# Mamba scan: the output added to the residual inside the scan, one tensor into the second normalization, and another order on ScalarE

### What is the reference?

```python
def _mamba3(x, in_proj, conv_w, conv_b, A_log, dt_bias, D, norm_w, out_proj):
    ...
    yg = y.reshape(b, l, D_INNER) * jax.nn.silu(z)
    yn = yg * jax.lax.rsqrt(jnp.mean(yg * yg, -1, keepdims=True) + EPS) * norm_w
    return yn @ out_proj
h_f = _mamba3(x, ...)                       # fwd weights
h_b = _mamba3(x[:, ::-1, :], ...)[:, ::-1, :]   # bwd weights
return h_f + h_b
...
t = t + _L1_attn_ref(_ln_t(t), ...)   # the Mamba layer
t = t + _L1_ffn_ref(_ln_t(t), ...)    # the spectral layer
```

### What does the change do?

ScalarE's copy of the output out of bank D becomes an addition on VectorE: it reads bank D and the residual's chunk (`old`), which SyncE has loaded, and SyncE stores the sum over the residual's chunk. The addition stands last in VectorE's half, behind the taps of the coming chunk. On ScalarE the second pair of squares moves behind the second tanh and the last two groups of exponentials. The second normalization loads one tensor and no longer adds or stores a sum. TensorE's and GpSimd's lists in the scan are unchanged.

```diff
@@ mamba_scan, scalar
-                def result(it, d, t, S):
-                    S["omm"].now(act, it, 1)
-                    S["stored"].before(act, it, 16)
-                    dst = t["ob"][:] if d == 0 else t["ob"][:, :, ::-1]
-                    act.activation(dst, t["D"][:].rearrange("p (b n) -> p b n", b=B), ACT.Copy).then_inc(S["ob"].sem, 1)
-                    S["ob"].now(act, it, 1)
-                    act.dma_start(ov[d][:, :, chunk(it, d), :], t["ob"][:]).then_inc(S["stored"].sem, 16)
...
                     if back:
                         run(squares, back, 0)
-                        run(squares, back, 1)
                     if front:
                         run(z_tanh, front, 1)
                         run(decays, front, 2)
                         run(decays, front, 3)
                     if back:
+                        run(squares, back, 1)
                         run(norms, back)
...
                     if coming:
                         run(raws, coming, (0, 1))
-                    if back:
-                        run(result, back)
                     if coming:
                         run(raws, coming, (2,))
@@ mamba_scan, vector
+                def result(it, d, t, S):
+                    S["omm"].now(v, it, 1)
+                    S["old"].now(v, it, 16)
+                    S["stored"].before(v, it, 16)
+                    dst, old = (t[n][:] if d == 0 else t[n][:, :, ::-1] for n in ("ob", "old"))
+                    v.tensor_tensor(dst, t["D"][:].rearrange("p (b n) -> p b n", b=B), old, ALU.add
+                                    ).then_inc(S["ob"].sem, 1)
...
                     if coming:
                         run(taps, coming, (0, 1))
+                    if back:
+                        run(result, back)
@@ mamba_scan, sync
+                def store(it, d, t, S):
+                    S["ob"].now(sp, it, 1)
+                    hold(sp, passed_sp)
+                    sp.dma_start(tv[:, :, chunk(it, d), :], t["ob"][:]).then_inc(S["stored"].sem, 16)
+
+                def total_in(it, d, t, S):
+
+                    S["ob"].before(sp, it, 1)
+                    D[1 - d]["sig"]["stored"].before(sp, it, 16)
+                    hold(sp, passed_sp)
+                    sp.dma_start(t["old"][:], tv[:, :, chunk(it, d), :]).then_inc(S["old"].sem, 16)
+
+                def half(back, rows, coming):
+                    run(total_in, back)
+                    if rows:
+                        run(rows_in, rows)
+                    if coming:
+                        run(chunk_in, coming)
+                    run(store, back)
@@ program
-    layer_norm(nc, sems, "ln1", [t0], None, hn1, g["c_mean"])
+    layer_norm(nc, sems, "ln1", tok, hn1, g["c_mean"])
     release(nc, sems)
-    mamba(nc, sems, g, hn1, (hf, hb))
+    mamba(nc, sems, g, hn1, tok)
     release(nc, sems)
-    layer_norm(nc, sems, "ln2", [t0, hf, hb], t1, hn2, g["c_mean"])
-    spectral(nc, sems, g, hn2, t1, out)
+    layer_norm(nc, sems, "ln2", tok, hn2, g["c_mean"])
+    spectral(nc, sems, g, hn2, tok, out)
```

More of the change, by code:

```diff
@@ L86, in release, with layer_norm @@
     sems.clear()
-def layer_norm(nc, sems, name, addends, total, out, c_mean):
+def layer_norm(nc, sems, name, src, out, c_mean):
     s = Scope(nc, sems, name)
-    na = len(addends)
     G, ITER = 4, TILES // 8
@@ L98, in layer_norm @@
         eps = s.sb("eps", [P, 1])
-        x = s.sb("x", [P, 2, na, G, BANK])
+        x = s.sb("x", [P, 2, G, BANK])
         xc = s.sb("xc", [P, 2, G, BANK])
@@ L105, in layer_norm @@
         var = s.ps("var", [P, G, BANK])
-        loaded, stored, sum_stored = ([s.sem(f"{n}{k}") for k in range(2)] for n in ("loaded", "stored", "sum_stored"))
-        w_in, summed, mean_done, centred, squared, var_done, logged, rooted, normed, eps_set = (
-            s.sem(n) for n in ("w_in", "summed", "mean_done", "centred", "squared", "var_done", "logged", "rooted",
+        loaded, stored = ([s.sem(f"{n}{k}") for k in range(2)] for n in ("loaded", "stored"))
+        w_in, mean_done, centred, squared, var_done, logged, rooted, normed, eps_set = (
+            s.sem(n) for n in ("w_in", "mean_done", "centred", "squared", "var_done", "logged", "rooted",
                                "normed", "eps_set"))
-        views = [a.rearrange("p (t n) -> p t n", n=G * BANK) for a in addends]
-        out_v = out.rearrange("p (t n) -> p t n", n=G * BANK)
-        tot_v = total.rearrange("p (t n) -> p t n", n=G * BANK) if total is not None else None
+        src_v, out_v = (a.rearrange("p (t n) -> p t n", n=G * BANK) for a in (src, out))
         flat = lambda ap: ap.rearrange("p g n -> p (g n)")
@@ L122, in _ @@
                         sp.wait_ge(centred, i * (2 * G) + (k + 1) * G)
[L123 to L126, removed]
+                        sp.dma_start(flat(x[:, k]), src_v[:, i * 2 + k, :]).then_inc(loaded[k], 16)
             @block.vector
@@ L134, in centre @@
                 def centre(i, k):
[L136 to L142, removed]
+                    v.wait_ge(loaded[k], i * 16 + 16)
                     for t in range(G):
                         v.wait_ge(mean_done, (i * 2 + k) * G + t + 1)
-                        v.tensor_tensor(xc[:, k, t], x[:, k, 0, t], mean[:, t], ALU.subtract).then_inc(centred, 1)
+                        v.tensor_tensor(xc[:, k, t], x[:, k, t], mean[:, t], ALU.subtract).then_inc(centred, 1)
                 def scale(i, k):
@@ L168, in _ @@
                     for k in range(2):
-                        pe.wait_ge(loaded[k], i * (16 * na) + 16 * na)
+                        pe.wait_ge(loaded[k], i * 16 + 16)
                         for t in range(G):
-                            if na > 1:
-                                pe.wait_ge(summed, (i * 2 + k) * ((na - 1) * G) + (na - 2) * G + t + 1)
                             pe.wait_ge(centred, (i * 2 + k) * G + t + 1 + G)
-                            pe.matmul(mean[:, t], mean_w[:], x[:, k, 0, t], start=True, stop=True
+                            pe.matmul(mean[:, t], mean_w[:], x[:, k, t], start=True, stop=True
                                       ).then_inc(mean_done, 1)
@@ L183, in _ @@
                     act.sem_inc(stored[k], 16)
-                    act.sem_inc(sum_stored[k], 16)
                 act.wait_ge(eps_set, 1)
@@ L190, in _ @@
                             act.activation(sq[:, t], xc[:, k, t], ACT.Square).then_inc(squared, 1)
-                        if total is not None:
-                            act.dma_start(tot_v[:, i * 2 + k, :], flat(x[:, k, 0])).then_inc(sum_stored[k], 16)
                         for t in range(G):
@@ L204, in _ @@
                     act.wait_ge(stored[k], 16 * (ITER + 1))
-                    if total is not None:
-                        act.wait_ge(sum_stored[k], 16 * (ITER + 1))
 PW = IMG + 2
@@ L840, in mamba_constants, with mamba @@
             "c_causal": np.tile(np.where(r[:, None] > r[None, :], MASK1, 0.0).astype(np.float32), (1, NH))}
-def mamba(nc, sems, g, hn, outs):
+def mamba(nc, sems, g, hn, total):
     s = Scope(nc, sems, "mb")
@@ L852, in mamba @@
         mamba_steps(nc, sems, g, hn, step)
-        mamba_scan(nc, sems, g, hn, step, outs)
+        mamba_scan(nc, sems, g, hn, step, total)
 def mamba_steps(nc, sems, g, hn, st):
@@ L1003, in _, with mamba_scan @@
                              ).then_inc(row_low, 1)
-def mamba_scan(nc, sems, g, hn, st, outs):
+def mamba_scan(nc, sems, g, hn, st, total):
     s = Scope(nc, sems, "mm")
@@ L1012, in mamba_scan @@
                gmm=1, w=4, xtmm=2, btmm=1, bt=1, xd=2, xdd=2, yomm=1, ydmm=2, y=2, yadd=2, gate=2, stmm=1, stmp=1,
-               st=1, sq=4, rs1=1, rs=1, yn=4, ytmm=2, yta=2, omm=1, ob=1, stored=16)
-    FROM = dict(scalar="evac thz lexp th bt sq yn yta ob stored", vector="taps zs silu w xd y yadd st",
+               st=1, sq=4, rs1=1, rs=1, yn=4, ytmm=2, yta=2, omm=1, ob=1, old=16, stored=16)
+    FROM = dict(scalar="evac thz lexp th bt sq yn yta", vector="taps zs silu w xd y yadd st ob",
                 tensor="proj zmm lmm gmm xtmm btmm yomm ydmm stmm ytmm omm", gpsimd="xc halo xdd gate stmp rs1 rs",
-                sync="xin rin")
+                sync="xin rin old stored")
     with s.stack:
@@ L1033, in mamba_scan @@
                 ("bt", [P, B, DS]), ("state", [P, H2, DI]), ("stmp", [P, H2, DI]), ("zs", [P, B, DI]),
-                ("y", [P, B, DI]), ("yn", [P, B, DI]), ("yt", [P, 2, B, CH]), ("ob", [P, B, CH]),
+                ("y", [P, B, DI]), ("yn", [P, B, DI]), ("yt", [P, 2, B, CH]), ("ob", [P, B, CH]), ("old", [P, B, CH]),
                 ("ssq", [P, B]), ("rs", [P, B]))}
@@ L1047, in mamba_scan @@
         hv = hn.rearrange("p (b c n) -> p b c n", b=B, n=CH)
-        ov = [o.rearrange("p (b c n) -> p b c n", b=B, n=CH) for o in outs]
+        tv = total.rearrange("p (b c n) -> p b c n", b=B, n=CH)
         DMAS = 3 + 2 * 6
@@ L1093, in _, with chunk_in @@
                 credits(sp, "sync")
```

(42 more changed lines are left out.)

### What did one profiled run look like?

How to read it: one execution, slowest core, us unless ns; L and a number is a source line. 1 busy time by engine, 2 the same in 40 slices (tenths; PEclk the granted TensorE clock), 3 DMA queues, 4 the chain that set the end, 5 groups by cost and what they waited for, 6 DMA issues and landing times. The chain is left out here.

```text
span 5141.2 us, 110710 instructions
## 1 busy us (share of the span) xinstructions
PE 4316.0 (84%) x41669; PEld 3024.6 (59%) x41852; DVE 2832.1 (55%) x4230; ACT 2336.0 (45%) x5020; POOL 889.7 (17%) x902
## 2 busy tenths in 40 slices
PE   7999967888866588888888886515999999999979
PEld 6777722222225466666666664213878787878865
DVE  2111065665421588888888885522655555645534
ACT  1111013554553477777777774402544444544420
POOL 2110012112000343444444341010000000000000
PEclk9999967998986799999999997657988898979879
DMA  1000011111123100000000003776333333333368
GB/s 51 29 33 16 12 40 50 38 38 50 50 83 125 27 28 28 26 26 28 28 27 26 28 26 142 272 112 215 78 82 76 87 82 82 82 81 81 78 140 234
DMA packets 350732, 364.06 MB, mean 71 GB/s; under 512 B 162160, under 2 KB 297456, under 8 KB 336432
## 3 DMA queue, kind: packets, MB, share of 16 engines
q1 hardware_dynamic: 290896, 236.78, 16.8%
q0 software_dynamic: 12480, 55.32, 4.4%
q10 hardware_dynamic: 47040, 67.12, 3.5%
HBM read 214.85 MB, written 139.98 MB: 69 GB/s over the span
## 5 line engine op out<-in xcount | busy, mean ns | idle before, releaser
L2177 DVE COPY cv_gm<-cv_pf 128x512 f32<-128x512 f32 x1024 | 666.0, 686 | 423.9 <-PE cv_pf L2097 423.0
L2213 ACT ACTIVATE cv_gm<-cv_pf 128x512 f32<-128x512 f32 x1024 | 564.6, 597 | 511.3 <-PE cv_pf L2097 510.0
L2097 PE MATMUL cv_pf<-cv_ph,st_mt 64*128 64x128 f32 x8192 | 634.0, 299 | 46.0 <-issue 43.8
L2097 PEld LDWEIGHTS cv_pf<-cv_ph,st_mt 64*128 64x128 f32 x8192 | 559.1, 207 | 165.5 <-issue 98.2
L2118 PE MATMUL cv_py<-cv_gm,cv_ux 128*32 128x128 f32 x16384 | 615.8, 296 | 1.5 <-ACT cv_gm L2213 0.3
L1478 DVE SCALAR_TENSOR_TENSOR mm_acc<-mm_raw,mm_cw,mm_acc 128x512 f32<-128x512 f32 x576 | 436.6, 798 | 111.9 <-ACT mm_acc L1378 107.1
L2118 PEld LDWEIGHTS cv_py<-cv_gm,cv_ux 128*32 128x32 f32 x16384 | 458.7, 118 | 50.1 <-issue 4.4
L714 ACT ACTIVATE att_e<-att_sc 128x512 f32<-128x512 f32 (+1 forms) x576 | 304.5, 559 | 344.1 <-PE att_sc L601 183.0
L794 DVE TENSOR_REDUCE att_mp<-att_pu 128x1 f32<-128x512 f32 (+2 forms) x576 | 344.5, 640 | 179.0 <-PE att_pu L688 80.3
L2058 POOL DMA_DIRECT2D y_prod<-cv_yp x64 | 56.8, 888 | 1472.2 <-DVE cv_yp L2185 1472.2
L688 PE MATMUL att_pu<-att_ks,att_qs 128*128 128x512 bf16 (+3 forms) x541 | 224.8, 426 | 69.2 <-DVE att_mp L794 57.6
(11 more groups left out here) (263 smaller groups left out, 7955.0 us busy)
## 6 DMA issues: line engine op xcount, KB each, us to landing
y_prod<-cv_yp POOLq DMA_DIRECT2D x64, 512.0 KB, 4.0
cv_yr<-y_prod SPq DMA_DIRECT2D x256, 128.0 KB, 3.3
ln_x<-t SPq DMA_DIRECT2D x16, 1024.0 KB, 4.8
hn<-ln_y ACTq DMA_DIRECT2D x16, 1024.0 KB, 4.9
mm_xin<-hn SPq DMA_DIRECT2D x64, 256.0 KB, 3.1
u<-dft_uo SPq DMA_DIRECT2D x16, 1024.0 KB, 4.7
cv_u<-u SPq DMA_DIRECT2D x128, 128.0 KB, 3.0
z_hat<-cv_zo SPq DMA_DIRECT2D x64, 256.0 KB, 3.3
```

The costliest lines, as they stand in the source:

```text
L2097: mm = pe.matmul(pf[:, n % 2, r, x * P:(x + 1) * P], mt[rows, par, half, 4 * n + x, :], ph[rows, k, par * P:(par + 1) * P], start=True, st ...
L2177: copy(gm[:, unit % 2, :, e0:e0 + 4], pf[:, n % 2, side].rearrange("p (x n) -> p n x", x=4)).then_inc(ready, 1)
L2213: evicting(act, lambda dst, src: act.activation(dst, src, ACT.Copy), 0)
```

### What were the times without the change?

| What | Value |
|---|---|
| time, median of 3 runs | 5153.77 us (5147.1 to 5178.68) |
| time of the profiled execution | 5143.07 us |
| span of the profiled execution | 5141.2 us |
| granted TensorE clock, mean of the span | 0.881 |
| PE, DVE, ACT, POOL busy, share of the span | 84%, 55%, 45%, 17% |
| halves of the scan (loads of its input chunks) | 64 |
| stretch of 2400 to 2900 us in the scan | 23 input chunks converted |
| VectorE adds a PSUM bank to 128x512 floats (L1530) | 0.67 to 0.68 us |
| first normalization (one tensor in), 20 us windows in which it works | 1480 to 1600 us |
| second normalization (three tensors in), 20 us windows | 3160 to 3300 us |

### What was expected?

The scan's loop from VectorE's taps over TensorE, ScalarE's exponentials and norms back to the taps was taken as the bound. 5154 us + 185 (64 halves) - 22 (second normalization) = 5317 us; predicted 5310 us, range 5215 to 5365 us.

### What happened to the run time?

The edit cost 2.2% of the run time.

| | before | after |
|---|---|---|
| time, median of 4 runs | 5166.23 us (5147.1 to 5199.29) | 5286.6 us (5283.69 to 5404.93) |
| ratio, 95% interval | | 1.0224 (1.0152 to 1.0296) |
| time and span of the profiled execution | 5143.07, 5141.2 us | 5286.11, 5284.3 us |
| mean half of the scan (first to last power on GpSimd, by 63) | 21.89 us | 24.40 us |
| second normalization (first load to the next stage's first) | 140.06 us | 118.46 us |

The ratio leaves out one slow execution, that of 5404.93 us. The kernel became 2.2% slower (1.5 to 3.0%).

What follows compares the result with a forecast made beforehand.

Steps and rivals of the forecast that it cites:

- Bank D: Scan, VectorE to TensorE: D comes free at 2504.2 behind the taps, so the gate starts about 2.1 us later.
- The exponentials: Scan, ScalarE: placed ahead of the squares, the last exponentials start about when they did, or 0.5 us later.
- The open latency: Scan, ScalarE and GpSimd: squares to end of power, 2.40 us once hidden under exponentials, lie open ahead of the norms.
- this second delay: Scan: squares and power open ahead of the norms, delaying the next taps; each half grows by 2.4 to 3.2 us.
- the first: Scan: late release of bank D moves the gate about 2.1 us; putting exponentials ahead of squares gives this back.
- The growth of a half: Scan: each half of about 21.3 us grows by 2.4 to 3.2 us, taken as 2.9; 64 halves give +185 us.
- The second normalization: Stage outside the scan: reading one tensor, it falls from 140 us to the first normalization's 118 us, -22 us.
- The other side: Scan: D's later release absorbed, VectorE keeps halves at 21.3 us, 5130 us; chances 0.11 within 1%, 0.11 faster by over 1%.
- The addition and the transfers: Scan: VectorE's added 0.68 us and ScalarE's saved copy of 0.6 us lie inside the waits; transfers got no term.
- the two delays: Scan: bank D's later release, about 2.1 us at the gate, and 2.4 us of squares and power ahead of the norms.

### Why was the prediction right, and what its sum had wrong?

The scan runs 64 halves; in each, the output of one direction's chunk is finished while the other direction's chunk is worked on. The pieces named here are VectorE's six multiply-adds on the coming chunk (the taps), TensorE's first product into PSUM bank D (the gate), ScalarE's exponentials, and the output's normalization: squares on ScalarE, a power on GpSimd, and the norms on ScalarE, which wait for that power.

The kernel was forecast at 5310 us (5215 to 5365) and took 5286.6 us, 2.2% more than before (ratio 1.0224, 1.0152 to 1.0296). The main cause is that VectorE empties bank D behind all six taps of the coming chunk, so that TensorE's gate and all that follows it in each half start late: with the addition put behind the first two taps, and nothing else changed, the kernel took 5168.55 us, ratio 1.0044 (1.0006 to 1.0083), and a half of the scan fell from 24.40 to 22.91 us. The new order on ScalarE decides by which path the delay costs. With the old order put back and the late addition kept, nothing was regained: 5300.6 us, ratio 1.0319 (1.0237 to 1.0400), because TensorE's lower clock then falls on products of the chain; with that clock kept up by added matmuls the kernel took 5171.55 us.

- **Bank D, right.** It was forecast that the gate would start 2.1 us later. Counted from the first tap it starts after 5.21 us where it started after 3.10 us: 2.11 us.
- **The exponentials, right.** They were forecast to start when they did, or 0.5 us later, because the squares no longer stand ahead of them. They start 14.60 us after the first tap, 0.21 us later.
- **The open latency, right in size, but not a cost by itself.** Squares and power were forecast to put 2.4 us on ScalarE ahead of the norms. From the squares' start to the norms' are 2.46 us, 1.51 of them idle, and the norms come 2.68 us later in the half. A regular half (one of the many of 23.8 to 23.9 us) grew by 2.64 us against the half that the forecast was read from (23.86 for 21.22 us), inside the forecast 2.4 to 3.2 us. The forecast put the whole growth on this second delay and held the first as given back. With the addition early, the norms wait for the power as long as in the kernel after (98.4 us over the scan, for 97.2 us), and the loss is 0.4% in place of 2.2%: the latency costs that much only where the late gate has already taken what the new order gave.
- **The growth of a half, too high in the sum.** The term "64 halves give +185 us" took 2.9 us of growth for each, read from one half and laid on a half of about 21.3 us. The halves before alternate between 21.5 and 22.7 us, 21.89 us in the mean, and the mean half after is 24.40 us: the regular ones lie at 23.9 us and 22 reach 24.2 to 32 us. The growth is 2.51 us, not 2.9 us, and 64 times that is 161 us, not 185.
- **The second normalization, right, on a loose reading.** -22 us were forecast; from its first load to the next stage's it fell from 140.06 to 118.46 us, -21.6 us. The 118 us that the forecast took from the first normalization are not by that measure, which gives 121.7 us there.
- **Nearer than the sum deserves.** The term for the halves was 24 us too high, the time before was taken as 5154 us where it later came out as 5166.23 us, and executions of the kernel before lay between 5147.1 and 5199.29 us. That the forecast came within 24 us is in part luck; that it lay in its range, and the direction, are not.
- **The other side.** It was held possible that the later release is absorbed and the half stays at its old length. It nearly is, but only under two conditions that the kernel after doesn't meet: with the old order of the squares, and with ten added matmuls that keep TensorE busy while it waits. Against the early addition with the same old order it then cost 0.28 us a half in the profiled executions (22.49 for 22.21 us). By the medians it is more, 5171.55 for 5121.19 us (ratios 1.0085 and 0.9987), or 0.8 us a half.
- **What the forecast did not see.** The lower clock of TensorE. With the old order put back alone, TensorE stands 2.48 us idle ahead of the gate, the granted clock behind it is 0.53, the gate's six products take 1.55 us for 0.98 us, and the mean half is 24.87 us; with matmuls in that gap the clock stays at 1.00, the half is 22.49 us and the kernel 5171.55 us. In the kernel after the idle time lies ahead of the turned output, and the slow matmuls behind it, up to the output projection (3.03 us for 1.88 us), have time; filling the gap there left regular halves at 23.8 to 23.9 us. So in the kernel after it is the chain (late gate, exponentials, squares, power, norms) that sets the regular half, and in the kernel with the old order it is the clock.
- **The addition and the transfers.** It was forecast that VectorE's addition lies inside the waits that the two delays make. With the addition behind the first two taps and the old order of the squares, the addition and the residual's transfers still in place, the kernel took 5121.19 us, ratio 0.9987 (0.9947 to 1.0027), so they are not what made the kernel slower. The half was 22.21 us in the profiled execution, the longest of ten, 0.32 us above the kernel before, or 20 us in all; the normalization saves as much. A gain of the change in its better order, if there is one, is under 0.6%.

Of the 143 us by which the two profiled executions differ, +157.9 lie in the scan and -21.6 in the normalization. The remaining 6.8 lie in stages whose work the change leaves as it was, and no run was made on them. In the traces of all six kernels that hold the change the spectral stages behind took 7.5 to 24.5 us longer than in the one trace of the kernel before; whether the change or chance does this stays open.

### What carries over to other kernels?

When the emptying of a PSUM bank moves to another engine, look first at where in that engine's fixed list it stands: an instruction of 0.68 us at the end of the list moved the next user of the bank by 2.1 us in the half read, and that user waited for it in 62 halves of 64. Moving work out of one wait can open the latency of the chain behind it, here squares, a power on GpSimd and the norms, so follow each reordered piece to the one that needs it. An edit that takes a wait away may move TensorE's idle time to where the work behind it is on the chain: before an edit is judged, read the granted clock right behind the new wait, not its mean.

### What was not expected of the hardware?

In the kernel with the late addition and the old order of the squares, a wait of 2.48 us without a matmul was followed by a granted clock of 0.53 over the next 3.6 us (1.00 ahead of it), and ten matmuls of no use in that wait, 2.33 us in all, kept it at 1.00 and shortened the kernel from 5300.6 to 5171.55 us (ratios to the kernel before of 1.0319 and 1.0085). A wait of similar length in the kernel after, 2.34 us, was followed by 5.6 us at a granted clock of 0.70. In the regular halves shown, the cost of the slow stretch went by the matmuls that fell into it: 1.6 us (24.1 for 22.5 us) with the gate and the chunk's products in it, nothing that a regular half of the kernel after shows with the output projection in it. Reading and writing bank D's sum in reversed order of tokens for one of the two directions costs VectorE nothing that shows: all 64 additions of the kernel after, half of them reversed, took 0.68 to 0.69 us.
